# A four-layer transformer megakernel: the DMA queue's program moved one slot ahead, two more attention units per layer transposed by TensorE, and two reads of the first attention's norms moved forward

### What does this kernel compute?

```python
def rmsnorm(x, w, eps=1e-5):
    var = jnp.mean(x * x, axis=-1, keepdims=True)
    return w * (x * jax.lax.rsqrt(var + eps))

# layer 0
q = rmsnorm(heads(hidden @ q_proj_w.T, 32), q_norm_w)
k = rmsnorm(repeat(heads(ctx @ k_proj_w.T, 8), 4), k_norm_w)
v = repeat(heads(ctx @ v_proj_w.T, 8), 4)
scores = einsum('bhqd,bhkd->bhqk', q, k) / sqrt(128) + mask
x = x + merge(einsum('bhqk,bhkd->bhqd', softmax(scores), v)) @ o_proj_w.T
# layer 2: no norms, a position bias (128 KB a unit) and a key mask are added to the scores
# layer 3: no norms, keys and values from [context, latents]
x = x + ffn(layernorm(x))      # another small network in each layer
```

### What was edited?

Four edits. `MOVED` falls from `UNITS - 4` to `UNITS - 6`: units 58 to 63 of each attention, not 60 to 63, are transposed by TensorE. The queue's program asks for weights, biases and `load_tail` one slot ahead (the first slab of the next period in slot 7), each load with the same wait for its buffer. In layer 0, VectorE reads the sums of the squared queries right after the scores of slots 2 and 6 instead of at the slot's end (the matmuls that make them stay at the end of TensorE's slot, and GpSimd's use of them stays too). And GpSimd normalises the key tile (`k_inv`) ahead of the weight scales in these slots, not behind them.

```diff
--- before.py
+++ after.py
@@ -97,7 +97,7 @@
 
     CHAIN = {"dve": {0: 0, 2: 16, 3: 8}, "pool": {0: 17, 2: 13, 3: 10}}
 
-    MOVED = UNITS - 4
+    MOVED = UNITS - 6
 
     def __init__(self, k, layer, dram, before, before_count):
         self.k, self.layer, self.dram = k, layer, dram
@@ -172,6 +172,8 @@
                 out.append(("f_main", 0))
             if t == 8:
                 out.append(("f_norm", slot))
+            if normed == 2:
+                out.append(("k_inv", slot // 4))
             if made is not None:
                 out.append(("w_sum", made, misc))
                 misc += 1
@@ -183,6 +185,7 @@
                 out.append(("k_rms", slot // 4))
                 if ok(b):
                     out.append(("scores", b))
+                out.append(("q_read", misc, slot // 4))
             if normed == 3:
                 out.append(("k_turn", misc, slot // 4))
                 misc += 1
@@ -310,20 +313,26 @@
                                    k.split[:, b % 2].rearrange("p i n -> p (i n)")[:, 0:n])\
                 .then_inc((s["pt0"], s["pt1"])[b % 2].sem, 16)
 
+        ahead = {0: {0: 1, 3: 2, 4: 3}, 2: {1: 1, 3: 2, 5: 3}, 3: {1: 1}}[self.layer]
+
+        def slab(t, n, g):
+            self.load(sp, self.kinds[n], g, self.NP + n + self.NK * parity(t), at(t, self.NK, self.NP + n - 1))
+
         def emit(t, events):
             kinds = {7: 1, 8: 0}.get(t, self.NK) if isinstance(t, int) else self.NK
+            if isinstance(t, int) and t == 0:
+                slab(t, 0, 0)
             for slot in range(8):
-                if self.layer == 2 and (not isinstance(t, int) or 0 <= 8 * t + slot - 4 < UNITS):
-                    bias(t, slot - 4)
-                n = {0: 0, 1: 1, 4: 2, 5: 3}.get(slot, 4) if self.layer == 0 else 4 if slot % 2 else slot // 2
+                if self.layer == 2 and (not isinstance(t, int) or 0 <= 8 * t + slot - 3 < UNITS):
+                    bias(t, slot - 3)
+                n = ahead.get(slot, kinds)
                 if n < kinds:
-                    kind = self.kinds[n]
-                    g = at(t, 1, 0 if kind == "o" else 1)
-                    self.load(sp, kind, g, self.NP + self.NK * 0 + n + (self.NK * parity(t)),
-                         at(t, self.NK, self.NP + n - 1))
+                    slab(t, n, at(t, 1, 0 if self.kinds[n] == "o" else 1))
+                if slot == 7 and (not isinstance(t, int) or t < 7):
+                    self.load(sp, "o", at(t, 1, 1), self.NP + self.NK * (1 - parity(t)), at(t, self.NK, self.NP + self.NK - 1))
                 if self.by_dma(t, slot - 5):
                     turn(t, slot - 5)
-                if isinstance(t, int) and t == 8 and slot == 1:
+                if isinstance(t, int) and t == 8 and slot == 0:
                     self.next.load_tail(sp)
 
         self.periods(sp, emit)
@@ -850,7 +859,7 @@
                                              op1=ALU.subtract).then_inc(s["k_nlo"].sem, 1)
                     dve.wait_ge(*s["k_nlo"].by(at(t, 2, part + 1)))
                     dve.tensor_copy(k.peak[:, 5:6], k.peak[:, 4:5]).then_inc(s["misc_read"].sem, 1)
-                elif e[0] == "q_sum":
+                elif e[0] == "q_read":
                     _, misc, part = e
                     dve.wait_ge(*s["misc"].by(at(t, self.misc_per, self.NP + misc + 1)))
 
@@ -1039,7 +1048,7 @@
                     pool.wait_ge(*s["w_lo"].by(at(t, self.NK, self.NP + n - 1)))
                     self.scales(pool, kind, self.NP + n + self.NK * par, pp, at(t, self.misc_per, self.NP + misc + 1),
                                 at(t, self.NK, self.NP + n + 1), t)
-                elif e[0] == "k_rms":
+                elif e[0] == "k_inv":
                     part = e[1]
                     pool.wait_ge(*s["k_tot"].by(at(t, 2, part + 1)))
                     pool.wait_ge(*s["k_n"].by(at(t, 2, part)))
```

### Where does the old version spend its time?

How to read it: one execution, slowest core, us unless ns; L and a number is a source line. 1 busy time by engine, 2 the same in 40 slices (tenths; PEclk the granted TensorE clock), 3 DMA queues, 4 the chain that set the end, 5 groups by cost and what they waited for, 6 DMA issues and landing times.

```text
span 2306.3 us, 40169 instructions
## 1 busy us (share of the span) xinstructions
PE 2123.8 (92%) x13684; PEld 1155.4 (50%) x13684; DVE 1324.1 (57%) x2695; ACT 1161.9 (50%) x3004; POOL 539.6 (23%) x936
## 2 busy tenths in 40 slices
PE   4899898999899889999999999998869799999998
PEld 2555555655554434555455455555424355555554
DVE  5566666666651465665566556655552456666654
ACT  4666566666412235555555455543232466666651
POOL 3332332323310312222222122212210122222221
PEclk9999999999989899999999999999889999999999
DMA  3111212211121112332323223212210132333221
GB/s 124 56 45 57 64 38 61 55 46 38 32 110 48 38 61 75 72 90 72 90 72 76 79 72 90 72 35 58 92 37 1 32 79 74 91 77 77 60 56 37
DMA packets 186725, 146.23 MB, mean 63 GB/s; under 512 B 163434, under 2 KB 171882, under 8 KB 176546
## 3 DMA queue, kind: packets, MB, share of 16 engines
q1 hardware_dynamic: 186082, 143.71, 22.8%
q10 hardware_dynamic: 448, 0.03, 0.0%
HBM read 102.29 MB, written 2.10 MB: 45 GB/s over the span
## 4 chain that ended last, share of the span: by engine, by line
PE 64%; DVE 14%; ACT 12%; issue 7%; DMA 1%; POOL 1%; SPq 0%; DVEq 0%; ACTq 0%; POOLq 0%
PE bank L84 18%; PE bank L85 17%; PE bank L86 17%; ACT m_E L460 3%; PE bank L1842 3%; PE bank L1488 2%; DVE m_Sm L886 2%; ACT m_arena L338 2%; ACT m_arena L439 2%; DVE m_x L937 2%; PE bank L1388 1%; DVE m_A L931 1%; DVE m_arena L732 1%; DVE m_nmax L903 1%; ACT m_arena L430 1%
## 5 line engine op out<-in xcount | busy, mean ns | idle before, releaser
L832 DVE TENSOR_TENSOR m_arena<-bank,m_arena 128x512 f16<-128x512 f32 x320 | 221.3, 691 | 486.3 <-ACT m_arena L439 486.0
L84 PE MATMUL bank<-m_input_parts,m_arena 128*128 128x512 f16 x1088 | 420.2, 386 | 8.8 <-DVE m_arena L832 2.6
L85 PE MATMUL bank<-m_input_parts,m_arena 128*128 128x512 f16 x1088 | 419.8, 386 | 0.0
L86 PE MATMUL bank<-m_input_parts,m_arena 128*128 128x512 f16 x1088 | 419.3, 385 | 0.0
L949 POOL TENSOR_TENSOR m_E<-m_E,m_rinv 128x512 f32<-128x512 f32 (+1 forms) x192 | 173.7, 905 | 795.0 <-DVE m_rinv L917 795.0
L460 ACT ACTIVATE m_E<-m_Sm,m_nmax 128x64 f32<-128x64 f32 (+1 forms) x512 | 185.4, 363 | 295.2 <-DVE m_nmax L903 148.4
L439 ACT ACTIVATE m_arena<-bank 128x512 f16<-128x512 f32 x320 | 189.3, 592 | 241.8 <-PE bank L86 241.4
L84 PE MATMUL bank<-m_wo_t,m_A 128*128 128x512 f16 x768 | 294.5, 383 | 0.0
L85 PE MATMUL bank<-m_wo_t,m_A 128*128 128x512 f16 x768 | 294.0, 383 | 0.0
L86 PE MATMUL bank<-m_wo_t,m_A 128*128 128x512 f16 x768 | 293.7, 382 | 0.0
L84 PE MATMUL bank<-m_arena,m_input_parts 128*128 128x128 f16 (+1 forms) x768 | 185.6, 273 | 7.2 <-DVE m_arena L837 6.3
(11 more groups left out here) (281 smaller groups left out, 4166.3 us busy)
## 6 DMA issues: line engine op xcount, KB each, us to landing
m_raw<-a_q SPq DMA_DIRECT2D x24, 1024.0 KB, 4.9
m_raw<-a_o SPq DMA_DIRECT2D x24, 1024.0 KB, 5.0
m_raw<-a_k SPq DMA_DIRECT2D x9, 1024.0 KB, 4.9
m_raw<-a_v SPq DMA_DIRECT2D x9, 1024.0 KB, 5.3
m_bias_in<-bias SPq DMA_DIRECT2D x64, 128.0 KB, 2.3
m_arena<-f_w SPq DMA_DIRECT2D x3, 1024.0 KB, 7.6
m_PT<-m_split SPq DMA_TRANSPOSE x180, 3.0
m_x<-x SPq DMA_DIRECT2D x2, 1024.0 KB, 7.1
```

The source lines that it names most:

```text
L84: pe.matmul(out, lhs[0], rhs[0], start=first, stop=False)
L85: pe.matmul(out, lhs[0], rhs[1], start=False, stop=False)
L86: return pe.matmul(out, lhs[1], rhs[0], start=False, stop=last)
L832: ins = dve.tensor_tensor(self.dest(name, part, 1), self.shaped(name, bank[m % 2][:, :]), self.dest(name, part, 0), ALU.subtract)
```

### What were the times without the change?

| | |
|---|---|
| measured time, median of 3 | 2300.43 us |
| the profiled execution's own time | 2308.12 us |
| its span in the profile | 2306.3 us |
| TensorE (PE) busy | 2123.8 us, 92% |
| VectorE (DVE) busy | 1324.1 us, 57% |
| ScalarE (ACT) busy | 1161.9 us, 50% |
| GpSimd (POOL) busy | 539.6 us, 23% |
| mean granted TensorE clock | 0.973 |
| first attention, 60 to 480 us: idle time of PE before the key transposes (L621), waiting for DVE m_qtot L862 | 16.1 us, 11 times |

### What was predicted before the run?

TensorE was taken to bound the kernel. From 2300.4 us, 9 us gained by layer 0's reads and 10 us at the attentions' ends, less 5 us for TensorE's added transposes, gave 2286.4 us; predicted 2286 us, between 2275 and 2296.

### What happened to the run time?

The edit saved 1.0% of the run time.

The changed kernel takes 2276.9 us, the median of 4 runs (2274.08 to 2283.06), beside 2299.9 us before in the same rounds: 23.0 us less, a ratio of 0.990 with a 95% interval of 0.9874 to 0.9927. The profiled execution took 2283.06 us, with a span of 2281.2 us, 25.1 us less than the span before. Runs of one kernel differ here by several us, so the parts of the gain are read from the profiles and then checked by timed kernels. In the profiles the units of layer 2 away from its edges and end repeat to 0.1 us; the edges of layer 0, the ends of layers 0 and 2 and what lies between the attentions vary by some us.

A forecast was written before the change was run, and what follows sets the result against it.

The forecast's parts named there:

- earlier weights change nothing where TensorE is full: Queue's loads asked for a slot ahead: earlier weights and biases gain nothing where TensorE is full; no term in the sum.
- The ends of the attentions: Three attentions' ends: 10 of 11.7 us of load waits gained, against about 5 us for six more units transposed by TensorE.
- The reads in the first attention: Layer 0, key transposes: the 19.8 us idle time goes, the wait for transposed keys takes over, half counted: 9 us gained.
- the stretch of layer 2 away from its edges and ends: Big attention of layer 2: TensorE hardly idles, so only the ends can change.
- the strongest way to a slower kernel: Layer 0: VectorE held in mid-slot, TensorE waits 1 us in each of 16 halves, about 2311 us; slower by over 0.2%: 0.05.

### Why was the prediction right about the time and partly wrong about its sources?

The forecast was 2286 us, between 2275 and 2296, with 0.84 for a faster kernel. Measured were 2276.9 us, inside the range and 9 us under the likeliest value: 23.0 us gained where 14 were forecast. That the time fell into the range is in part luck. Of the three parts, each timed alone, one was forecast at 9 us and gave 4.4, one at a net 5 us and gave 11.3, and one was put at nothing and gave 8.8; the first error hid a part of the other two.

**The main causes are two, of about the same size.** Two more units of each attention are transposed by TensorE, so that the loads for the next feed-forward no longer stand behind a DMA transpose: this alone gives 11.3 us (95% interval 7 to 16), and 9.9 of the 23.0 us are lost without it. And one load of 1 MB is asked for a slot ahead of the loop's back edge and not right behind it: this alone gives 8.8 us (interval 5 to 12), and 7.5 of the 23.0 us are lost without it. The two together, with nothing else changed, give 20.9 us. Which of them is the larger is not shown.

**The load behind the back edge was put at nothing.** The period loop's back edge is the branch from the end of its body to its start. The 1 MB slab of output weights was asked for right behind it, where TensorE's next instructions had to come by DMA as well. With that load alone moved a slot ahead, the kernel took 2293.06 us and not 2301.9 us; with everything changed except that load, it took 2286.41 us. In layer 2, TensorE idled 2.40 and 2.56 us behind the two back edges, with no engine to wait for, and at most 0.1 us in the changed kernel. The profile puts 11.9 of the 25.1 us between the two spans at the four back edges of layers 0 and 2: idle time behind the branch and, at one edge of layer 2 and both of layer 0, a lower granted clock as well (0.97, 0.96 and 0.91 before, 1.00 after). Only for layer 2 does the clock go with the load: in layer 0 it was 0.95 at both edges in a kernel with the load ahead too. In layer 0 a part was TensorE's wait for the slab's sum of squares, 2.9 and 2.7 us before, 1.3 and 1.4 us after; what share of the 5.3 us there is which was not separated, and single profiles differ there by up to 4 us.

The prediction said that earlier weights change nothing where TensorE is full. This step was wrong: in layer 2 TensorE is full between the edges and not at them. A window of 100 us, from 1000 to 1100 us, read 100, and the first edge's idle time came from 1105.5 to 1107.9 us. The row of its small matmuls of 128x128 did name 6.7 us of "issue", idle time in which it waited for no engine. Of these, 4.96 us are the two edges of layer 2; the other 1.7 us lie just ahead of unit 32's addition in layer 0 and stayed (1.65 us) when the slab alone was moved. Layer 3 is the control: there the same slab comes at the same edges, the units take 27.62 us at an edge and elsewhere alike, before and after, and over the two later passes of the loop no instruction packet comes at all. From 1944.6 to 2165 us of the kernel before, the DMA shows one queue:

```profile
q1 hardware_dynamic: 36094, 17.81, 32.3%
```

The Trainium skill, in "Runtime: NRT & Kernel Launch", section "Instruction fetch mechanics", says that engines refill their instructions by DMA in blocks of 16 KiB, and that a taken branch whose target is not in the window that the engine holds forces such a fetch before work goes on. The trace agrees: the packets of one instruction queue, q8, are of 16 KB (109 of them make 1.79 MB in the kernel before), and at the edges of layer 2 TensorE stands still until instruction packets have come. The page also gives TensorE room for 2,048 instructions; by counts of the profile's windows one pass of the loop has about 2,320 matmuls and weight loads in layer 2 (291 and 290 in 4 of its 16 units) and about 1,410 in layer 3 (177 and 175), an estimate that fits the edges with a fetch in layer 2 and without one in layer 3. That a bulk load in front of the fetch is what makes it dear is what the runs here show, 2.5 us a time.

**The ends of the attentions were worth twice the forecast, and for another reason.** At the end of each attention the next feed-forward's first matmuls waited 3.5, 4.1 and 4.1 us for loads. The prediction counted 10 us for having these loads asked for a slot sooner, less 5 us for six more units transposed by TensorE. The runs part these two. With units 58 and 59 by DMA again, and the loads still asked for in the earlier slot, the kernel took 2288.77 us, and TensorE waited 3.7, 3.7 and 2.9 us for the loads, nearly as before. With these units by TensorE and the loads in their old slot, it took 2289.85 us against 2301.13 us, 11.3 us less. The queue's program runs in order: the transpose of unit 59 (of 64) waits for VectorE's low part of its probabilities, and the loads stood behind it. Without it they were asked for 6.6 us sooner in layer 2. The prediction had named this ("with no transposes of units 58 and 59 ahead of them") but took the two as one term and the transposes as a cost. Their cost was there: 3.3 us more of TensorE's work and 5.4 us more of idle time ahead of it. But the waits for loads, 11.7 us, and other idle time at the ends went in exchange, and the net was 10 to 11 us, not 5. The step that failed is this term of the sum: the net gain at the ends was mis-sized by half. A part of it is the clock: in layer 3, from unit 52 to 63, 2.9 of the 5.0 us are less idle time and 2.1 us are TensorE's work at a granted clock of 1.00 and not 0.95. All four profiled kernels in which TensorE transposes units 58 and 59 have 1.00 there, the other four 0.95 to 0.98.

**The reads in the first attention were mis-sized.** VectorE now reads the sums of the squared queries earlier, so that TensorE's transposes of the keys need not wait for it. It was forecast that this wait, 19.7 us, would move to the scores, which need the transposed keys, and half of it be gained, 9 us. All of it moved: the scores' wait for the keys went from 4.2 to 25.1 us, and the two waits together from 23.9 to 25.1. With these reads alone the kernel took 2297.47 us and not 2301.9, 4.4 us less (interval 2 to 9). In the profiles the first 52 units of layer 0, edges left out, take 381.1 to 381.3 us in the four kernels with the old reads and 378.2 to 378.8 us in the four with the new ones: some 2.6 us, 0.2 us for each half period. The failing step is this term of the sum: 9 us were counted because VectorE's chain would be shorter by the moved reads in each of 16 halves of a period. They were read off one half, in which the two reads take 0.50 us (275.09 to 275.59 us) and the copy 0.32; in the median of all 16 the copy takes 0.175 us. A usual half of the kernel before, and the same one of the changed kernel, VectorE:

```profile
162.83 0.42 DVE L903 TENSOR_REDUCE m_nmax<-m_Sm 128x4 f32<-128x256 f32 x1
...
166.50 0.74 DVE L732 SCALAR_TENSOR_TENSOR m_arena<-m_raw,m_w_scale,m_arena 128x512 f16<-128x512 f32 x1
167.16 0.23 DVE L858 TENSOR_SCALAR m_qtot<-bank,m_eps_q 128x16 f32<-128x16 f32 x1
167.42 0.17 DVE L862 COPY m_qtot<-m_qtot 128x16 f32<-128x16 f32 x1
167.51 0.85 DVE L886 SCALAR_TENSOR_TENSOR m_Sm<-bank,m_rq,m_mask 128x64 f32<-128x64 f32 x4
```

```profile
162.82 0.42 DVE L912 TENSOR_REDUCE m_nmax<-m_Sm 128x4 f32<-128x256 f32 x1
163.16 0.23 DVE L867 TENSOR_SCALAR m_qtot<-bank,m_eps_q 128x16 f32<-128x16 f32 x1
163.43 0.92 DVE L871 COPY m_qtot<-m_qtot 128x16 f32<-128x16 f32 x1
...
167.16 0.85 DVE L895 SCALAR_TENSOR_TENSOR m_Sm<-bank,m_rq,m_mask 128x64 f32<-128x64 f32 x4
```

From the maximum (TENSOR_REDUCE) to the next scores' step, the head of the chain to the keys, it is 4.68 us before and 4.34 after: the two reads have left the chain, and no more. In some halves even this is lost, as here in the changed kernel:

```profile
408.18 0.23 DVE L867 TENSOR_SCALAR m_qtot<-bank,m_eps_q 128x16 f32<-128x16 f32 x1
408.44 1.01 DVE L871 COPY m_qtot<-m_qtot 128x16 f32<-128x16 f32 x1
409.77 0.18 DVE L926 RECIPROCAL m_rinv<-m_rsum 128x4 f32<-128x4 f32 x1 [0.32 <-ACT m_E L469]
...
411.95 1.01 DVE L741 SCALAR_TENSOR_TENSOR m_arena<-m_raw,m_w_scale,m_arena 128x512 f16<-128x512 f32 x1 [0.35 <-POOL m_eps_k L958]
412.88 0.85 DVE L895 SCALAR_TENSOR_TENSOR m_Sm<-bank,m_rq,m_mask 128x64 f32<-128x64 f32 x4
```

The weights' low part (L741) waits 0.35 us for a scale that GpSimd now makes after the keys, and takes 1.01 us where it took 0.74. So the scores' step starts 5.04 us after the maximum began (407.84 to 412.88 us), where a half of this kind had 4.83 before (270.76 to 275.59). Over the 15 halves that can be matched in the two traces the chain is 0.18 us shorter in the mean, 2.7 us in all.

GpSimd has another effect, which costs nothing here. Its product of 128x512 runs beside VectorE's copy of 16 numbers per partition:

```profile
408.38 1.04 POOL L958 TENSOR_TENSOR m_arena<-m_arena 128x512 f32<-128x512 f32 x1 [0.17 <-DVE m_nmax L912]
```

The copy takes 1.01 us where it took at most 0.32, and ends with the product (409.45 and 409.42 us). From 100 to 560 us its mean is 765 ns over 13 copies, 197 ns before. But it lies in a gap: the reciprocal behind it starts 1.93 us after the maximum began, and 1.92 before (270.76 to 272.68). The Trainium skill, "SBUF — State Buffer", section "SBUF: two separate sides", says that a VectorE operation in a two-port mode and a GpSimd operation contend for a shared port pair, and that whichever starts first keeps it for its whole instruction. If the copy runs in such a mode, then by that rule the copy, which started 0.06 us after the product, had to wait for it; the trace agrees, for both end within 0.03 us. That it is the port was not tried by a run of its own.

**What was right:** that the first attention's wait for VectorE's read would move and to what; that the waits for the next feed-forward's loads would go; that the stretch of layer 2 away from its edges and ends would not change (515.33 us both times); and that the strongest way to a slower kernel, 2311 us, was given a small chance: VectorE, held in mid-slot by the early read, waited there only 1.9 us in all from 100 to 560 us, and TensorE's wait for VectorE's part of the mix fell from 2.6 to 1.0 us.

### What carries over to other kernels?

Keep bulk loads away from a loop's back edge where the loop's instructions have to be fetched again: here they came over the same DMA engines, and 1 MB ahead of them cost some 2.5 us of TensorE at each edge of layer 2, with a lower clock behind one of them. In layer 3, whose shorter loop fetched nothing, the same load cost nothing. In an in-order queue, look at what each entry waits for: the loads for the next stage were late because one transpose stood in front of them. Asking for them a slot earlier hardly helped while it stood there (waits of 10.3 us in all and not 11.7); giving it to a busy engine did. And idle time that a trace books as "issue" is to be placed on the timeline before an engine is called full.

### What did the runs show of the hardware that was not expected?

- At the second back edge of layer 2 an idle time of some 2.5 us was followed by a lower granted clock (0.59 in 3.3 us before; 0.60 with the slab put back). The window of that edge has 0.97 in all four profiled kernels with the slab behind the edge, and 1.00 in all four with it ahead. The first edge, with as much idle time, kept 1.00. Why the two differ is open.
- Behind the back edges of layer 2 TensorE idled 0.0 to 0.2 us in the four profiled kernels without a 1 MB load there, against 2.4 to 2.6 us with it (the kernel before and the one with the slab put back). In two more kernels with that load there the first edge had 2.8 us; at the second the profile put 2.0 and 2.1 us down to a wait for VectorE, so VectorE was late there too, and why is open.
- A loop pass of about 1,410 matmuls and weight loads (layer 3) ran twice more without one instruction packet in 220 us; one of about 2,320 (layer 2) fetched in every pass.
- A VectorE copy of 128x16 took 175 ns in its median before and 918 ns in the changed kernel, where it lies beside GpSimd's product of 128x512; wherever the two overlapped, the copy ended within 0.05 us behind the product.
